# A graph layer with other group sizes: 28, 24, 20, 16, 10 and 6 chunks in place of 24, 20, 18, 16, 14 and 12

## The edit

Only the list of group sizes changes. The octets become 17, 15, 13, 11, 8 and 6, again 70 in all. All that is derived from the list follows: the sizes of the buffers, the shapes in the ranking of a group's edges, and the order of the events.

```diff
-    BINS = [24, 20, 18, 16, 14, 12]
+    BINS = [28, 24, 20, 16, 10, 6]
     NBINS = len(BINS)
     first_chunk = [sum(BINS[:g]) for g in range(NBINS + 1)]
     OCT = 8
     octets = [-(-(TILES * n + (NB * (P - 1)) // P) // OCT) for n in BINS]
```

## The program it belongs to

```python
h   = max(layernorm(x), 0)
e   = silu(concat(h[src], h[dst], radial) @ We1 + be1)   # radial = sum(edge_attr ** 2)
e   = silu(e @ We2 + be2)
e   = e * sigmoid(e @ Wa + ba)
agg = segment_sum(e, src)                                # 3,125 x 64
out = x + silu(concat(h, agg) @ Wn1 + bn1) @ Wn2 + bn2
```

## Where the time went without the edit

| | before |
|---|---|
| median of 3 runs | 713.88 us (713.48 to 716.71) |
| the profiled execution | 714.69 us, span 712.9 us |
| busy: PE, DVE, ACT, POOL | 466.4, 458.3, 230.2, 440.8 us |
| the scatters, 416 of them | 424.1 us busy, mean 1,019 ns, 51% of the chain that ended last |

### One profiled run, no edit

One profiled execution on the slowest core, in us unless ns is written; L12 is line 12 of the kernel. 1 busy time (PEld: TensorE's weight loads), 2 busy tenths in 40 slices (PEclk: granted clock), 3 DMA queues, 4 the chain that ended last, 5 costly groups with the idle time before them and its releaser, 6 DMA issues.

```text
span 712.9 us, 18923 instructions
## 1 busy us (share of the span) xinstructions
PE 466.4 (65%) x6522; PEld 376.6 (53%) x6523; DVE 458.3 (64%) x1036; ACT 230.2 (32%) x430; POOL 440.8 (62%) x467
## 2 busy tenths in 40 slices
PE   0463375554127876857777767876877787777765
PEld 0423333322116765746666656765767676666654
DVE  5873566664013678558776588674787878777771
ACT  2221110001013344334443344343344444444432
POOL 6302567777777777777777777777777777700000
PEclk9999999999999999889999989898799999999988
DMA  5731758774344334233344244433344322021001
GB/s 157 254 104 39 243 172 255 221 219 83 74 115 101 86 103 108 74 104 100 95 108 88 59 125 104 104 81 105 84 100 110 89 73 71 28 91 47 2 1 46
DMA packets 65747, 75.28 MB, mean 106 GB/s; under 512 B 26173, under 2 KB 40011, under 8 KB 65648
## 3 DMA queue, kind: packets, MB, share of 16 engines
q1 hardware_dynamic: 42565, 39.42, 24.0%
q10 hardware_dynamic: 9770, 20.70, 8.0%
q0 software_dynamic: 13312, 13.87, 6.0%
HBM read 38.24 MB, written 35.70 MB: 104 GB/s over the span
## 4 chain that ended last, share of the span: by engine, by line
POOL 51%; issue 20%; PE 12%; DVE 8%; DMA 4%; SPq 2%; ACT 2%; POOLq 0%; DVEq 0%; ACTq 0%
POOL binned L674 51%; PE z_ps L1275 2%; PE acc L1141 1%; PE za_ps L1258 1%; DMA b_table<-ab_parts 1%; DMA arena<-in_src_dram 1%; SPq L493 1%; PE za_ps L1266 1%; PE acc L1284 1%; DMA binned<-rows,row_of 1%; ACT e L764 1%; DMA back<-binned 1%; DVE bench L1034 1%; DVE bench L904 1%; DVE bench L888 1%
## 5 line engine op out<-in xcount | busy, mean ns | idle before, releaser
L674 POOL DMA_INDIRECT binned<-rows,row_of x416 | 424.1, 1019 | 174.6 <-issue 166.0
L1216 PE MATMUL p_ps<-window,onehot 122*128 122x65 bf16 x416 | 58.1, 210 | 115.0 <-issue 57.1
L750 ACT COPY rows<-p_ps 128x260 f32<-128x260 f32 x104 | 39.2, 377 | 242.6 <-DMA binned<-rows,row_of 130.8
L1216 PEld LDWEIGHTS p_ps<-window,onehot 122*128 122x128 bf16 x416 | 43.9, 107 | 129.3 <-issue 110.1
L1034 DVE TENSOR_TENSOR bench<-za_ps,back 128x512 f32<-128x512 f32 x70 | 48.3, 690 | 95.9 <-PE za_ps L1258 95.0
L1275 PE MATMUL z_ps<-we,e 128*128 128x128 f32 x560 | 90.7, 311 | 0.0
L1258 PE MATMUL za_ps<-ab_parts,bench 125*128 x1680 | 72.7, 207 | 23.7 <-ACT bench L777 14.2
L764 ACT ACTIVATE e<-za_ps,be_col 128x512 f32<-128x512 f32 x70 | 48.1, 688 | 114.8 <-PE za_ps L1266 114.6
L1275 PEld LDWEIGHTS z_ps<-we,e 128*128 128x128 f32 x560 | 76.0, 211 | 17.0 <-issue 17.0
L1258 PEld LDWEIGHTS za_ps<-ab_parts,bench 125*128 125x128 bf16 x1680 | 66.7, 107 | 33.7 <-issue 16.9
L1284 PE MATMUL acc<-message,bench 128*128 128x64 bf16 x560 | 68.3, 205 | 6.2 <-DVE message_low L1062 5.7
(11 more groups left out here) (190 smaller groups left out, 746.2 us busy)
## 6 DMA issues: line engine op xcount, KB each, us to landing
back<-binned SPq DMA_DIRECT2D x70, 260.0 KB
dst_bc<-dst_rows SPq DMA_DIRECT2D x104, 112.0 KB
binned<-rows,row_of POOLq DMA_INDIRECT x416
window<-b_table SPq DMA_DIRECT2D x104, 42.0 KB
binned<-zeros ACTq DMA_DIRECT2D x1, 3900.0 KB, 14.9
binned<-zeros ACTq DMA_DIRECT2D x1, 3380.0 KB, 13.5
binned<-zeros ACTq DMA_DIRECT2D x1, 3120.0 KB, 13.8
binned<-zeros ACTq DMA_DIRECT2D x1, 2860.0 KB
```

The lines of the kernel that those rows point to most:

```text
L674: nc.gpsimd.indirect_dma_start(out=binned[g][:, :], out_offset=bass.IndirectOffsetOnAxis(ap=row_of[g][:, t:t + 1], axis=0), in_=rows[c % R ...
L1216: nc.tensor.matmul(p_ps[:, j * FW:(j + 1) * FW], onehot[s][0:K1, edges], window[s][0:K1, HI * F:PF + 1], start=(j == 0), stop=False)
```

## Expected

Scatters and octets bound the kernel in turn; after the change, 25 octets from 544.5 us take 148.9 us and the closing 33.7 us, a span of 727.1 us. Predicted: 728 us, between 721 and 736 in 8 of 10 cases.

## Measured

New time over old: 1.0238, so slower.

| | after |
|---|---|
| median of 4 runs | 730.91 us (730.13 to 732.57); beside it, before 713.68 us (712.6 to 716.71) |
| ratio after / before | 1.0238, 95% interval 1.0201 to 1.0274 |
| the profiled execution | 731.2 us, span 729.4 us |
| busy: PE, DVE, ACT, POOL | 468.4, 458.6, 231.1, 436.9 us |

The change makes the kernel about 17 us slower. Medians are of all runs of a kernel, ratios of those runs alone that were not in the chip's slower state. No engine has much more work: TensorE's busy time rose by 2.0 us, ScalarE's by 0.9 us and VectorE's by 0.3 us; GpSimd's fell by 3.9 us.

A forecast was written before the change was run, and what follows sets the result against it.

The forecast's parts named there:

- before, scatters and octets end together: End of the kernel before: last group's first octet read at 626.59, 4.3 us after the last scatter; VectorE waited only 0.97 us.
- a smaller last group gives nothing: Tail: nine octets cut to six would save 17.5 us only if earlier octets were done, which they won't be.
- The pace of the octets: Queue from the fourth group on: eleven octets at 6.1 us beside chunks, fourteen at 5.84 us, together 148.9 us.
- closing: End of the kernel, after the row of octets: 33.7 us, added to reach the span.
- The opening: Before the first scatter: ranking ends at 56.69 us, 8 us ahead of it, and can bear two more pieces.
- what decides when the fourth group is read: Fourth group's first read: complete 16 chunks before the end, at 540.2 us, and not readable before 544.5.
- The strongest way to the other side: VectorE's idle 1.0 to 1.6 us before additions: half closed by a longer queue, 25 octets at 5.3 us, about 711 us.

## Review

### Why the prediction was right, and which of its steps missed

The forecast was slower, 728 us within 721 to 736; the measured median was 730.91 us, against 713.68 us before. An octet below is a set of eight tiles of 128 edge rows, the unit in which a group of chunks, once all of it is scattered to DRAM, is read back and worked off by TensorE, VectorE and ScalarE.

**The main cause.** After the change the queue of octets ends the kernel, and no longer the last scatter, which starts 3.3 us earlier than before. When the fourth group is first read (546.86 us in the trace after), 25 octets are still to be done, one after another, at 5.8 to 6.1 us each on the engines; before, the last wait for a read-back came at 626.59 us and had nine octets behind it. Two measurements show this cause. With the first three groups as before, the last two as changed and a fourth of 26 chunks, whose end left 30 octets in place of 25, the kernel took 754.53 us: 5 octets of 5.88 us more, less 5.1 us for a boundary read earlier. And with octets made lighter, 4.4 to 4.6 us each, the changed sizes were 9.6 us faster than the sizes of before (692.1 against 701.68 us). What is made of a group size thus depends on how the pace of the octets stands to the pace of the scatters.

**The step "before, scatters and octets end together" held.** In the kernel before, VectorE waited only 0.97 us for the first octet of the last group, so neither the scatters nor the octets had room. With octets 1.4 us lighter the same place showed a wait of 21.57 us. It was this balance that the change upset.

**The step "a smaller last group gives nothing" held.** Three octets fewer behind the last scatter were worth 17.5 us only if those before were done. After, the read-backs of the last two groups cost VectorE no wait at all: their data lay ready while the queue was still at earlier octets.

**The pace of the octets held.** Forecast were 6.1 us with a chunk beside each octet and 5.84 us without; measured, from read to read, 6.05 us for the eleven octets of the fourth group, beside which the last chunks stand, and 5.82 us for those behind. Counted from the first read of the fourth group to the end, the forecast had 182.6 us (148.9 of octets and 33.7 of closing), and the trace has 182.5 us (546.86 to 729.4).

**The opening cost nothing that could be measured, as forecast.** The first scatter started at 64.1 us in place of 64.7 us. The first octets of the first group were read 19 us later (228.33 in place of 209.56 us), but a kernel with a first group of 28 chunks and late groups as before had a ratio of 1.0019 (0.9982 to 1.0057) to the kernel before.

**The step that missed: what decides when the fourth group is read.** The forecast let the queue begin there, as soon as the group's last scatter had landed and been read back, at 540.2 + 4.3 = 544.5 us. The read came at 546.86 us, 2.4 us later, which is the whole difference between the forecast span of 727.1 us and the measured 729.4 us. That it is so small is luck, as two errors nearly cancel. The last scatter of the group (64 scatters before the last of all) started at 533.96 us:

```profile
533.96 1.05 POOL L674 DMA_INDIRECT binned<-rows,row_of  x1 [0.30 <-issue]
```

Its record ended at 535.01 us, 5.2 us earlier than forecast, and from there to the read it took 11.85 us in place of 4.3. So the group's data did not decide. By the data alone the read would have come at 539 to 541 us, an estimate from the 5.25 us (the last group before) and 7.05 us (the fourth group of the kernel with 30 octets behind it) that lay there between the start of the last scatter and the first read.

The third group's octets decided. The chain of work that ended last leaves the scatters at 463.87 us, just when the third group is read for the first time (462.25 us, 38 octets to do). From there it runs through octet after octet: the 13 of the third group, with 16 chunks beside them, took until 546.86 us, 84.6 us, and VectorE waited for no read-back between the two first reads. So the queue that ends the kernel has 38 octets and begins one group earlier than forecast. This is read from the chain of one trace; no run moved the third boundary alone.

The last link before the read goes through the queue of SyncE, which issues the loads. In the fixed order of events it first has to load what a later chunk needs (L493 reads where its window starts), and that only after TensorE has done the products of the chunk whose buffers are used again:

```profile
538.18 0.45 PE turn_ps L1232 x8
538.62 1.27 issue
539.90 0.19 PE p_ps L1216
...
540.81 1.07 SPq L493
...
544.01 2.83 DMA back<-binned
546.86 0.17 DVE node_no L1015
```

The read-back went out at 544.01 us, 10 us after that scatter had started, and VectorE waited 2.28 us for it. What an order of events that reads back earlier would give was not tried.

**The strongest way to the other side did not come.** It held that a longer queue of ready octets might close half of the 1.0 to 1.6 us for which VectorE idles before each addition, and the time would then be 711 us. In the queue of 25 the wait was still 1.07 us on the mean, from 0.41 to 2.12 us:

```profile
595.36 0.69 DVE L1034 TENSOR_TENSOR bench<-za_ps,back 128x512 f32<-128x512 f32 x1 [2.12 <-PE za_ps L1258]
...
635.86 0.69 DVE L1034 TENSOR_TENSOR bench<-za_ps,back 128x512 f32<-128x512 f32 x1 [0.41 <-PE za_ps L1258]
```

In all 25 it ended with TensorE's products of the first layer (L1258), which the addition needs, and not with a read-back.

### What to carry to other kernels

Where data becomes ready in groups at one pace and is consumed at another, write down for each group boundary the time when the group can be read plus the work still to be consumed from that group on; the end is the largest of these sums, not the one of the last group. A group can be read only when its data has landed and the fixed order of the engines has come to it; in the changed kernel the chain that ended last left the scatters at the third of six groups already. Shrinking the last group moves work to earlier boundaries and pays only while the last one is the largest, which shows in the profile as a long wait for the last group's read-back: 0.97 us here, against 21.57 us in the kernel with lighter octets. And a size tuned to a balance must be chosen anew whenever one of the two paces changes: a cut of 1.2 to 1.4 us an octet turned 17 us of loss into 9.6 us of gain.

### What the runs showed of the hardware

The time from a scatter's record to readable data has a part that the record of GpSimd does not hold. In the trace before, the last scatter's record and the chain of waits from it read:

```profile
621.34 1.39 POOL L674 DMA_INDIRECT binned<-rows,row_of  x1 [0.31 <-issue]
```

```profile
621.34 2.62 DMA binned<-rows,row_of
624.03 2.53 DMA back<-binned
```

GpSimd's record ends 1.39 us after its start, the data counts as landed after 2.62 us, and the read-back of 260 KB takes 2.53 us more. The time to landing is not constant: the scatters at which the chain left GpSimd took 3.49 us in the changed kernel and 3.50 us in the one with 30 octets behind the fourth group. The Trainium skill, on the page "Perfetto Trace Analysis", section "DMA Instruction — SWDGE (GPSIMD)", says that such a record ends when the descriptors are written and not when the data has moved; the 1.23 us between the two rows agree with it.
